# Splitting the short tile's dense sum over five places in the short hops of a graph network kernel, with a PSUM bank of its own

**Profile.** How to read it: one execution, slowest core, us unless ns; L and a number is a source line. 1 busy time by engine, 2 the same in 40 slices (tenths; PEclk the granted TensorE clock), 3 DMA queues, 4 the chain that set the end, 5 groups by cost and what they waited for, 6 DMA issues and landing times.

```text
span 1262.1 us, 19518 instructions
## 1 busy us (share of the span) xinstructions
PE 1233.0 (98%) x7413; PEld 604.6 (48%) x7413; DVE 628.3 (50%) x1552; ACT 395.8 (31%) x916; POOL 855.4 (68%) x937
## 2 busy tenths in 40 slices
PE   5999999999999999999999999999999999999997
PEld 4655554444444444444544454444444544454443
DVE  7876653444455555333443345555433433354555
ACT  6676764422333331111221122222111111112222
POOL 8677775777377755776577657772777477747773
PEclk8999999999999999999999999999999999999999
DMA  5343343544255643444354435553444344435553
GB/s 181 111 125 112 110 122 105 151 136 131 78 141 155 146 121 103 129 132 122 107 154 133 119 101 146 147 151 89 131 130 126 95 130 127 131 91 149 153 162 90
DMA packets 110069, 160.04 MB, mean 127 GB/s; under 512 B 43719, under 2 KB 82225, under 8 KB 109970
## 3 DMA queue, kind: packets, MB, share of 16 engines
q0 software_dynamic: 40480, 110.54, 31.0%
q1 hardware_dynamic: 69416, 48.13, 12.9%
q10 hardware_dynamic: 74, 0.05, 0.0%
HBM read 120.51 MB, written 32.10 MB: 121 GB/s over the span
## 4 chain that ended last, share of the span: by engine, by line
PE 91%; POOL 3%; DVE 3%; issue 1%; DMA 1%; ACT 1%; POOLq 0%; DVEq 0%; ACTq 0%
PE pb L1405 67%; PE pb L1266 7%; PE pb L1319 4%; PE pb L1268 3%; PE pb L1285 2%; PE pb L1161 2%; POOL GB L942 2%; PE pb L1410 1%; PE pb L1291 1%; PE pb L1383 1%; DMA GB<-vh,KS 1%; PE pb L1194 0%; DVE V L1744 0%; POOL gT L825 0%; POOL t L910 0%
## 5 line engine op out<-in xcount | busy, mean ns | idle before, releaser
L942 POOL DMA_INDIRECT GB<-vh,KS x837 | 812.7, 971 | 378.1 <-issue 248.2
L1405 PE MATMUL pb<-V,A 128*128 128x512 f16 x4104 | 945.2, 379 | 0.0
L1405 PEld LDWEIGHTS pb<-V,A 128*128 128x128 fp8e4 x4104 | 394.9, 98 | 431.0 <-issue 8.3
L1789 DVE SCALAR_TENSOR_TENSOR pb<-pb,cst,t 128x256 f32<-128x256 f32 (+1 forms) x200 | 97.7, 488 | 365.0 <-ACT t L1120 365.0
L1120 ACT ACTIVATE t<-pb,cst 128x256 f32<-128x256 f32 (+1 forms) x224 | 105.2, 470 | 433.7 <-PE pb L1410 399.9
L1266 PE MATMUL pb<-Whl,gT 128*128 128x512 f16 x384 | 134.7, 381 | 2.0 <-DVE gT L1730 1.4
L1761 DVE SCALAR_TENSOR_TENSOR V<-V,pb 128x256 f16<-128x256 f16 (+1 forms) x200 | 83.8, 421 | 83.1 <-ACT V L1090 82.9
L1090 ACT ACTIVATE V<-pb 128x256 f16<-128x256 f32 (+1 forms) x200 | 76.1, 383 | 139.8 <-DVE pb L1789 139.8
L1268 PE MATMUL pb<-Whl,gT 128*128 128x256 f16 x384 | 104.7, 273 | 0.0
L1632 DVE TENSOR_REDUCE stat<-V 128x1 f32<-128x256 f16 x225 | 91.5, 412 | 0.2
L1780 DVE TENSOR_REDUCE ast<-A 128x1 f32<-128x610 uint8 x100 | 77.9, 779 | 0.0
(11 more groups left out here) (227 smaller groups left out, 682.7 us busy)
## 6 DMA issues: line engine op xcount, KB each, us to landing
vh<-V SPq DMA_DIRECT2D x216, 128.0 KB
GB<-vh,KS POOLq DMA_INDIRECT x837, 2.8
xr<-in_x SPq DMA_DIRECT2D x24, 128.0 KB, 2.7
out<-g SPq DMA_DIRECT2D x24, 128.0 KB, 1.9
xr<-in_W SPq DMA_DIRECT2D x22, 128.0 KB, 2.4
V<-in_xt SPq DMA_DIRECT2D x5, 512.0 KB, 5.7
gT<-w SPq DMA_TRANSPOSE x46
V<-in_xt SPq DMA_DIRECT2D x1, 640.0 KB, 4.2
```

The source lines that it names most:

```text
L942: pool.indirect_dma_start(GB[:, slot, :], None, vh[vbuf[(L, k + 1)]][:, :], bass.IndirectOffsetOnAxis(ap=KS[:, p:p + 1], axis=0))\
L1405: mm = pe.matmul(acc[:, :], A8[:, a, t * P:(t + 1) * P], src[:, a, :], start=False, stop=(n == NT - 1), skip_group_check=True)
L1789: dve.scalar_tensor_tensor(hi, hi, cst[0:r, 1, t:t + 1], lt, ALU.mult, ALU.add).then_inc(S["s_d1"], 1)
```

**Starting point.**

- median of three runs: 1263.37 us (1263.03 to 1264.45)
- the profiled execution: 1263.82 us, span 1262.1 us
- granted TensorE clock, mean: 0.993
- PE busy: 1233.0 us (98%)
- DVE busy: 628.3 us (50%)
- ACT busy: 395.8 us (31%)
- POOL busy: 855.4 us (68%)
- dense sums, 128x512 matmuls (L1405): 945.2 us, x4104
- the short tile's pairs (L1383 and L1385): 16.9 us each, x144 each
- chain that ended last: PE 91%, POOL 3%, DVE 3%

**Computes.**

```python
def _tagconv(x, src, dst, norm, W, b):
    out = x @ W[0]
    h = x
    for k in range(1, K + 1):
        msg = norm[:, None] * h[src]
        h = jax.ops.segment_sum(msg, dst, num_segments=x.shape[0])
        out = out + h @ W[k]
    return out + b

h = relu(_tagconv(x, src, dst, norm, W1, b1))
h = relu(_tagconv(h, src, dst, norm, W2, b2))
x = _layernorm(x + _tagconv(h, src, dst, norm, W3, b3), axis=-1)
```

**Change tried.** In the six short hops the short tile's dense sum is cut into five parts. Source tiles 0 to 4 are added behind dense target 14 (with the projection of the tile ahead of them, or, in layer 0, a projection begun inside target 13), 5 to 9 behind 15, 10 to 14 behind 16, 15 to 19 behind 17, and 20 to 24 at the old place behind target 18. Since the sum stays open over four targets, the short tile has PSUM bank 6 for itself in these hops, and the dense targets rotate over banks 0, 1, 2 and 5 and no longer over five.

```diff
+TAILED = {14: 5, 15: 10, 16: 15, 17: 20}
@@ schedule
-                    if i + 1 < len(dense(L, k)):
+                    if i + 1 < TD:
                         out.append(("S", 0, k, dense(L, k)[i + 1]))
-                    elif k > 0:
+                    elif i + 1 == len(dense(L, k)) and k > 0:
                         out.append(("S", 0, k - 1, DENSE[0]))
                     out += [("S", 0, k, tile_of(st)) for st in sequence(L, k)[at:steps.get(i, at)] if st % GV == 0]
+                    if i == min(TAILED) - 1 and (L, k) not in LONG:
+                        out.append(("S", 0, k, NT - 1))
@@ banks
+            elif k < 3 and t == NT - 1:
+                b = 6
+                free.append(free.pop(free.index(b)))
             else:
-                b = next(i for i in free if not few or i < 5)
+                b = next(i for i in free if (not few or i < 5) and (i < 6 or k == 3 or (L, k) in LONG))
@@ tensor engine
+            def tail_blocks(L, k, first, last):
+                e = pe_no[(L, k, NT - 1)]
+                acc, src = PB[e], V[vbuf[(L, k + 1)]]
+                if first == 0:
+                    if L == 0:
+                        pe.wait_ge(S["s_pm"], s_no[(L, k, NT - 1)] + 1)
+                    else:
+                        emptied(p_of[user[e]])
+                        tail(L, k, acc)
+                    if (L, k) == (0, 1):
+                        pe.wait_ge(S["s_at"], len(DENSE))
+                for a in range(first, last):
+                    pe.matmul(acc[0:HALF, 0:F], AT[:, a, TC:TC + HALF], src[:, a, 0:F], start=False, stop=False,
+                              skip_group_check=True)
+                    pe.matmul(acc[HALF:P, 0:F], AT[:, a, TC:TC + HALF], src[:, a, F:512], start=False,
+                              stop=(a == NT - 2), skip_group_check=True)
@@ work: the waits and the projection of the short tile only where k == 3; then
-                    for a in range(NT - 1):
-                        for other in within.get(a, ()):
+                    for place in sorted(within):
+                        for other in within[place]:
                             work(other)
-                        pe.matmul(acc[0:HALF, 0:F], AT[:, a, TC:TC + HALF], src[:, a, 0:F], start=False, stop=False,
-                                  skip_group_check=True)
-                        pe.matmul(acc[HALF:P, 0:F], AT[:, a, TC:TC + HALF], src[:, a, F:512], start=False,
-                                  stop=(a == NT - 2), skip_group_check=True)
+                    tail_blocks(L, k, max(TAILED.values()), NT - 1)
@@ main loop of the tensor engine
                     work(it)
+                if it[0] == "P" and k < 3 and t in TAILED and (it[1], k) not in LONG:
+                    ends = [0, *TAILED.values()]
+                    at = list(TAILED).index(t)
+                    tail_blocks(it[1], k, ends[at], ends[at + 1])
```

More of the change, by code:

```diff
@@ L1360, in work @@
                     return
-                if L == 0:
+                if L == 0 and (k == 3 or t < NT - 1):
                     pe.wait_ge(S["s_pm"], s_no[(L, k, t)] + 1)
-                elif e in user:
+                elif e in user and (k == 3 or t < NT - 1):
                     emptied(p_of[user[e]])
@@ L1373, in work @@
                 acc = PB[e]
-                if L > 0:
+                if L > 0 and (k == 3 or t < NT - 1):
                     mm = tail(L, k, acc) if t == NT - 1 else project(L, k, t, acc)
@@ L1377, in work @@
                     src = V[vbuf[(L, k + 1)]]
-                    if (L, k) == (0, 1):
-                        pe.wait_ge(S["s_at"], len(DENSE))
-                    for a in range(NT - 1):
-                        for other in within.get(a, ()):
+                    for place in sorted(within):
+                        for other in within[place]:
                             work(other)
-                        pe.matmul(acc[0:HALF, 0:F], AT[:, a, TC:TC + HALF], src[:, a, 0:F], start=False, stop=False,
-                                  skip_group_check=True)
-                        pe.matmul(acc[HALF:P, 0:F], AT[:, a, TC:TC + HALF], src[:, a, F:512], start=False,
-                                  stop=(a == NT - 2), skip_group_check=True)
+                    tail_blocks(L, k, max(TAILED.values()), NT - 1)
                     mm = pe.matmul(acc[0:HALF, 0:F], AT[:, NT - 1, TC:TC + HALF], src[:, NT - 1, 0:F], start=False,
```

**Outcome.** The kernel now needs 0.73% more time.

The changed kernel takes 1272.87 us (median, 1271.87 to 1274.08) against 1263.2 us for the kernel before: a ratio of 1.0073, 95% interval 1.0063 to 1.0083, slower by 9.2 us (8.0 to 10.5). The plain difference of the two medians is 9.7 us. The profiled execution took 1271.48 us with a span of 1269.7 us, granted clock 0.993 as before.

What follows compares the result with a forecast made beforehand. TensorE, 98% busy, was taken to set the pace, except at the end, which hangs on target 18's eviction chain. Terms 2.6 + 0.55 + 3.3 + 0.4 = 6.9 us slower; forecast 1269.8 us, range 1266.0 to 1273.0.

Steps and rivals of the forecast that it cites:

- The end hangs on target 18: Last hop: work put ahead of target 18 delays the end in full, 2.6 us, plus 0.55 us for five shape changes.
- Cuts cost at each change of matmul shape: Short hops: about 0.1 us per change; six changes, 0.65 us, in each of five hops, 3.3 us; five in the last.
- The bank rule costs nothing: No term in the sum; the prediction said only that no row shows TensorE waiting for an eviction at a hop's end.
- Later gathers and bunched evictions: At hop ends evictions bunch, so the next hop's first gathers, for some of which TensorE already waits, start slightly later: 0.4 us.
- The way to the other side, a hidden stall that vanishes: Rival: shape changes free, hidden stalls at five hops' ends vanish, 0.8 us each, giving 1262.0 us; faster at 0.05.

**Why the time rose by 9.2 us, and where the prediction missed.**

The time rose because the change removes no work and adds three delays. In the last hop all that was put ahead of target 18, the last dense target, delays the end in full: 3.5 us. Cutting the short tile's sum into parts costs changes of matmul shape in the five other short hops: 4.2 us. And the rule that keeps a PSUM bank for the short tile makes TensorE wait at the start of layers 1 and 2: 1.3 us.

The prediction gave 1269.8 us. Its terms added up to a rise of 6.9 us, but 1269.8 lies only 6.4 us above the 1263.37 us that it had for the kernel before; its own sum would have given 1270.3 us. The direction and the two large costs were right. The measured 1272.87 us lies just inside the upper edge of the range, 1273.0: one cost was not in the sum at all, another was counted too low, and a term of 0.4 us for which the traces show nothing made up a little of that, by luck.

**The end hangs on target 18: right.** This is the largest cost in any one hop. In the last hop ACT and DVE evict and normalise three targets behind target 18 without a pause, and in the kernel before DVE came to the short tile 2 us after TensorE had finished it. So the projection and 20 pairs, moved ahead of target 18, delay the end in full: 3.51 us with their cuts, against 3.15 forecast (2.6 for the moved work and 0.55 for the cuts; it is the cuts that were too low, as told next). With the short tile left whole in the last hop alone, target 18 was 0.00 us late over that hop, and the stretch from there to the end did not take up the 2.6 us of moved work; the kernel was 6.8 us slower than the kernel before and not 9.2. With the move made in one part the last hop cost 2.85 us.

**Cuts cost at each change of matmul shape: right in kind, too few counted.** The four short hops of layers 1 and 2 other than the last cost 0.91 us each (one of them 0.93), and 0.65 was forecast. With a single moved part it fell to 0.28 to 0.36, so the cuts are the cause. A change of shape measures 0.1 us on each side, as forecast, but two things were missed. Behind target 14 the part does not touch the gather matmuls: a wide projection of the next gathered tile stands between, which makes seven changes (two each behind 14, 15 and 17, one behind 16) and not six. And the halves of the short tile are uneven, four projection matmuls for the low half and two for the high one, which the whole block partly evens out at its end and the cut one does not: one slot of 0.11 us. Seven changes at 0.095, the slot, and four slow first pairs at 0.02 are 0.86 us, near the 0.91 measured. The short hop of layer 0 cost 0.58: no projection stands there with the parts, so no slot is lost, and one change of shape that the kernel before made at the hop's end is gone. Forecast for the five hops were 3.3 us, measured 4.2.

**The bank rule costs nothing: wrong.** The prediction had no term for it. It said that no row shows TensorE waiting for an eviction at a hop's end. Between the hops of a layer that holds. At the change of layer it does not: in the kernel before, TensorE waits there twice for 0.3 us on DVE's `w` (L1798), which takes a tile out of its bank. That is where the new wait arises. The new bank rule also keeps target 0 of layers 1 and 2 off bank 6, which at that point is the bank that has been free longest. Target 0 then takes a bank in which a tile projected moments ago still waits for DVE: TensorE stands still for 1.86 us at each of the two places. Part of that is given back, since the small waits that were there before (1.4 us at the first place) shrink, and 0.66 us remains each time, 1.3 us in all. The bank rule alone, with the short tile's sum left whole, cost 0.65 and 0.67 us at these places, nothing in the short hops, and 1.0016 in the ratio (1.0006 to 1.0026). The change with bank 6 allowed for that one target lost the waits for V and both growths.

**Later gathers and bunched evictions, 0.4 us: wrong.** Nothing of it is seen: the gather matmuls waited 0.1 us over the whole run against 0.5 before, and from one hop to the next within layers 1 and 2 the lag grows by nothing beyond the cuts.

**The way to the other side, a hidden stall that vanishes:** there was none. Between the parts the lag is flat, and no short hop became shorter.

Put together, 0.6 + 1.3 + 3.7 + 3.5 = 9.1 us by the trace, beside 9.2 us by the runs. One thing stays open. In the kernel with one moved part the clock fell to its lower level behind one of the two 1.86 us waits, which cost 1.2 us more (1.84 against 0.66). Whether that happens in some executions of the changed kernel too is not known; its profiled execution does not show it.

**What to carry to other kernels.**

Before moving work, ask what the last eviction chain hangs on: here it was target 18 and not the last matmul, so every microsecond of TensorE ahead of it was paid in full, while the same work behind it was free: there TensorE was done 2 us before DVE came to it. Count changes of matmul shape as you count instructions, by looking at what really stands next to each block, and keep halves that run side by side in balance within each part. When a buffer is set aside for one user, walk the rotation of the remaining ones through the stages around it: the shortage showed not where the buffer was needed but at the first target of the next layer, where one more condition in the rule took the wait away.

**What the hardware showed beyond that.**

The cost of going between 128x128, 128x64 and 128x32 matmuls is about 0.1 us a change with nobody waiting for anything: the trace has it as idle time of the weight loads, put down to "issue". The waits of the changed kernel over the whole span:

```profile
PEld pb L1342 <- issue: 8.0, 24, 0.4
```

Each of the 24 is the start of a part that begins with a pair, at 0.33 us. The matmuls start only about 0.1 us late there: the dense target's last matmul, 0.27 us long, still runs through most of the gap.

A wait of 1.86 us, with TensorE busy before it, was followed by a clock at 1.2 GHz (granted clock 0.50) for about 3.5 us in one place of the eight where the traces of four kernels have that wait; in the seven others the granted clock stayed at 1.00. The Trainium skill, page "TensorE: Matmul & The Clock Gate", section What's actually happening, describes a gate that sets the array's clock by how busy it has been recently; the one drop fits that, and the seven others show that a wait of this length does not always bring it about.
